# Outer quarters of the tokens first, halves that run ahead, GpSimd in the norm, and two queues for the lane loads

**Trace summary.** One profiled execution on the slowest core, in us unless ns is written; L12 is line 12 of the kernel. 1 busy time (PEld: TensorE's weight loads), 2 busy tenths in 40 slices (PEclk: granted clock), 3 DMA queues, 4 the chain that ended last, 5 costly groups with the idle time before them and its releaser, 6 DMA issues. The chain is left out here.

```text
span 269.4 us, 3378 instructions
## 1 busy us (share of the span) xinstructions
PE 217.3 (81%) x867; PEld 143.6 (53%) x867; DVE 205.4 (76%) x882; ACT 139.6 (52%) x254; POOL 36.4 (13%) x29
## 2 busy tenths in 40 slices
PE   7920675947786778827799999899999999999974
PEld 3620443634544456412464686566666776667742
DVE  3855899989999998888879569875687857776753
ACT  3240335295655533950473884755666656565640
POOL 7000000000000000029001000053230301110422
PEclk9995586898799999975999999999999999999987
DMA  5055399320111121000000000000000000000001
GB/s 200 0 162 103 59 386 375 105 62 31 51 38 58 33 60 47 0 0 4 0 0 0 0 2 1 0 1 0 0 2 0 0 2 8 33 1 0 2 0 39
DMA packets 9798, 12.57 MB, mean 47 GB/s; under 512 B 1180, under 2 KB 8604, under 8 KB 9524
## 3 DMA queue, kind: packets, MB, share of 16 engines
q1 hardware_dynamic: 9604, 11.83, 14.2%
q10 hardware_dynamic: 176, 0.54, 0.5%
HBM read 8.50 MB, written 3.80 MB: 46 GB/s over the span
## 5 line engine op out<-in xcount | busy, mean ns | idle before, releaser
L1108 PE MATMUL bank<-ring,c 128*128 128x256 f32 (+2 forms) x80 | 28.6, 444 | 34.1 <-DVE ring L824 34.1
L995 DVE TENSOR_TENSOR act<-silu,bank 128x512 f32<-128x512 f32 x42 | 28.8, 687 | 29.8 <-ACT silu L692 29.0
L692 ACT ACTIVATE silu<-bank 128x512 f32<-128x512 f32 x42 | 25.0, 598 | 34.9 <-PE bank L1198 34.9
L586 ACT ACTIVATE K<-bank,c 128x256 f16<-128x256 f32 (+2 forms) x40 | 17.6, 509 | 47.5 <-PE bank L1109 47.5
L824 DVE TENSOR_TENSOR_SCAN ring<-mring,ring,Dk 128x32 f32<-128x32 f32 x141 | 40.1, 285 | 1.4 <-DMA Dk<-dist_dram 1.4
L1108 PEld LDWEIGHTS bank<-ring,c 128*128 128x128 f32 x80 | 15.6, 220 | 44.4 <-DVE ring L824 30.4
L1196 PE MATMUL bank<-xT_hi,gu_hi 128*128 128x512 f32 x84 | 36.3, 432 | 0.3 <-DVE act L995 0.3
L1198 PE MATMUL bank<-xT_hi,gu_lo 128*128 128x512 f32 x84 | 33.3, 397 | 0.0
L1197 PE MATMUL bank<-xT_lo,gu_hi 128*128 128x512 f32 x84 | 33.2, 395 | 0.0
L816 DVE TENSOR_TENSOR mring<-ring 128x32 f32<-128x32 f32 x142 | 27.3, 192 | 5.9
L1008 DVE TENSOR_TENSOR act_lo<-act,act_hi 128x512 fp32r<-128x512 f32 x42 | 30.9, 736 | 0.9 <-issue 0.7
(11 more groups left out here) (177 smaller groups left out, 376.0 us busy)
## 6 DMA issues: line engine op xcount, KB each, us to landing
gu_w<-w_gu SPq DMA_DIRECT2D x1, 2688.0 KB, 11.2
sign_dram<-K SPq DMA_DIRECT2D x16, 128.0 KB, 1.7
dn_w<-w_down SPq DMA_DIRECT2D x1, 1344.0 KB, 14.8
dist_dram<-DT SPq DMA_DIRECT2D x4, 256.0 KB, 2.4
Dk<-dist_dram SPq DMA_DIRECT2D x8, 128.0 KB
masks<-sign_dram SPq DMA_DIRECT2D x15, 64.0 KB
x<-x_tok SPq DMA_DIRECT2D x1, 512.0 KB, 4.5
ctxT<-ctx_t ACTq DMA_DIRECT2D x1, 512.0 KB, 4.7
```

Of the source, the lines that this page charges most:

```text
L586: nc.scalar.activation(K[:, t + 1 + plane:t + 1 + plane + n, :, plane], bank[group % 4][:, plane * ROWS:plane * ROWS + n * LANE_COLS].rear ...
L692: nc.scalar.activation(silu[:, v % 2, :], bank[v % 2][:], ACT.Silu).then_inc(silu_ready, 1)
L995: product = nc.vector.tensor_tensor(out=act[:, v % 2, :], in0=silu[:, v % 2, :], in1=bank[2 + v % 2][:], op=ALU.mult)
L1108: mm(dst, ident, left, start=True, stop=False)
```

**Starting point.**

| what | us |
|---|---|
| median of 3 runs (271.49 to 272.37) | 272.24 |
| profiled execution, its own time | 271.17 |
| profiled execution, span | 269.4 |
| VectorE busy in the span | 205.4 (76%) |
| TensorE matmuls busy in the span | 217.3 (81%) |
| ScalarE busy in the span | 139.6 (52%) |
| GpSimd busy in the span | 36.4 (13%) |
| first norm's last product ends | 10.76 |
| store of one part of the distances (256 KB), issue to landing, median of 4 | 2.4 |
| first scan of the sweep starts | 22.76 |

**Reference program.**

```python
D = sqrt(max(aa + bb - 2 * small @ large.T, 0))   # small: context, large: layernorm(x)
R[i, j] = D[i, j] + min(R[i-1, j], R[i, j-1], R[i-1, j-1])
# the path goes back from R[-1, -1]; a tie goes to the diagonal, then up, then left
expanded[j] += context[i]                         # for each (i, j) on the path
x = x + tanh(g_xattn) * expanded
x = x + tanh(g_ffn) * moe(layernorm(x))
```

**Modification.** The host lays the tokens out by quarters 0, 3, 1, 2, so that the first half of the tiles holds the two outer quarters and the second the two middle ones; the reversed copy now reverses within a half. `x` is loaded in two halves, and norm, transposes, dots and roots run half by half; GpSimd makes the normalised tiles of the middle half. The matmuls that put the context's lengths into a part's bank are spread between the dots. The stores are cut in three pieces (near quarter, middle half, outer quarter) for each direction. Lanes 0, 1, 2 and 4 are loaded from ScalarE's queue, the others from SyncE's. Later, GpSimd's product that makes `exit2` is cut into two instructions that reorder the quarters, ScalarE's reversal of the path goes by halves, and the column tables and the host's output follow the new order.

```diff
 RING = 4 * GROUP
 SKEW = LAG * (LANES - 1)
 STEPS = P + SKEW
+QUARTER = ROWS // 4
+NEAR, MIDDLE, OUTER = range(3)
+ON_ACT = (0, 1, 2, 4)
 STARTS = [*range(0, P, GROUP), P, P + 4, P + 8, P + 12, STEPS]
...
             return g * D_PROBLEM + c * P + i
-        def dist_store(part):
-            h, direction = part // DIRS, part % DIRS
-            dst = bass.AP(dist_dram.tensor, dist_at(direction * BATCH, h * P, 0), [[P, P], [D_PROBLEM, BATCH], [1, P]])
-            return dst, DT[:, part, :, :]
+        def dist_store(piece, direction):
+            first, at, count, half = ((0, 0, QUARTER, 0), (0, QUARTER, P, 1), (QUARTER, 3 * QUARTER, QUARTER, 0))[piece]
+            dst = bass.AP(dist_dram.tensor, dist_at(direction * BATCH, at, 0), [[P, count], [D_PROBLEM, BATCH], [1, P]])
+            return dst, DT[first:first + count, half * DIRS + direction, :, :]
+        def piece_of(lane):
+            return (NEAR, MIDDLE, MIDDLE, OUTER)[lane * LANE_COLS // QUARTER]
         def lanes_load(lane):
...
         @block.sync
         def _(sp):
-            sp.dma_start(x[:], x_tok).then_inc(x_in, 16)
+            for h in range(HALVES):
+                own = slice(h * BATCH, (h + 1) * BATCH)
+                sp.dma_start(x[:, own], x_tok[:, own]).then_inc(x_in[h], 16)
             sp.dma_start(c32[:], const32).then_inc(c32_in, 16)
             sp.dma_start(gin[:], gates).then_inc(gates_in, 16)
-            for part in range(HALVES * DIRS):
-                sp.wait_ge(dist_ready, part + 1)
-                sp.dma_start(*dist_store(part)).then_inc(dist_stored[part // DIRS], 16)
+            for piece in (NEAR, MIDDLE, OUTER):
+                for direction in range(DIRS):
+                    sp.wait_ge(dist_ready, (DIRS if piece == MIDDLE else 0) + direction + 1)
+                    sp.dma_start(*dist_store(piece, direction)).then_inc(dist_stored[piece], 16)
             sp.wait_ge(cleared, 2)
             for lane in range(LANES):
-                if lane * LANE_COLS % P == 0:
-                    sp.wait_ge(dist_stored[lane * LANE_COLS // P], 16 * DIRS)
-                sp.dma_start(*lanes_load(lane)).then_inc(lane_in[lane], 16)
+                if lane not in ON_ACT:
+                    sp.wait_ge(dist_stored[piece_of(lane)], 16 * DIRS)
+                    sp.dma_start(*lanes_load(lane)).then_inc(lane_in[lane], 16)
             sp.dma_start(xnT[meeting, 0, :], const_meet).then_inc(table_in, 16)
             for lane in range(LANES):
                 sp.wait_ge(lane_in[lane], 16)
...
+            pool.wait_ge(rstd_ready, 1)
+            for n in range(BATCH, TILES):
+                nc.gpsimd.tensor_scalar(xn[:, n, :], x[:, n, :], mv[:, n, 0:1], rstd[:, n:n + 1],
+                                        ALU.subtract, ALU.mult).then_inc(middle_xn_ready, 1)
             pool.wait_ge(up_label_ready, 1)
             pool.wait_ge(c16_in, 16)
             pool.wait_ge(labels_ready, 1)
...
                                     op=ALU.add).then_inc(upsum_ready, 1)
             pool.wait_ge(upsum_ready, 1)
             pool.wait_ge(copied, BLOCK + 1)
-            nc.gpsimd.tensor_tensor(out=exit2[:], in0=upsum[:], in1=signs[:, :, 0, :], op=ALU.mult).then_inc(exit_ready, 1)
+            for h, quarters in enumerate((slice(0, 4, 3), slice(1, 3))):
+                nc.gpsimd.tensor_tensor(out=exit2[:, :, h * P:(h + 1) * P].rearrange("p r (q c) -> p r q c", c=QUARTER),
+                                        in0=upsum[:].rearrange("p r (q c) -> p r q c", c=QUARTER)[:, :, quarters],
+                                        in1=signs[:, :, 0, :].rearrange("p r (q c) -> p r q c", c=QUARTER)[:, :, quarters],
+                                        op=ALU.mult).then_inc(exit_ready, 1)
             pool.wait_ge(x1_ready, HALVES)
             nc.gpsimd.memset(actor[32:ACTOR_PAD, :], 1.0).then_inc(actor_ones, 1)
...
             sc.wait_ge(cleared, 1)
             nc.scalar.activation(std[:], ones[:, 0:TILES], ACT.Sqrt).then_inc(act_step, 1)
             sc.wait_ge(act_step, 1)
+            def deviation(h):
+                own = slice(h * BATCH, (h + 1) * BATCH)
+                sc.wait_ge(var_ready, h + 1)
+                nc.scalar.activation(std[:, own], var[:, own], ACT.Sqrt).then_inc(std_ready, 1)
+            def straight(h):
+                sc.wait_ge(xnT_psum, BATCH * (h + 1))
+                nc.scalar.activation(xnT[:, 0, h * 512:(h + 1) * 512], bank[h][:], ACT.Copy, scale=-2.0).then_inc(xnT_ready, 1)
+            def root(part):
+                sc.wait_ge(sqdist_ready, BATCH * (part + 1))
+                nc.scalar.activation(DT[:, part], DT[:, part], ACT.Sqrt).then_inc(dist_ready, 1)
+            deviation(0)
             sc.wait_ge(ctx_in, 16)
             for direction in range(DIRS):
                 own = slice(direction * 512, (direction + 1) * 512)
                 nc.scalar.activation(ctxsq[:, own], ctxT[:, own], ACT.Square).then_inc(ctxsq_ready, 1)
-            sc.wait_ge(var_ready, 1)
-            nc.scalar.activation(std[:], var[:], ACT.Sqrt).then_inc(std_ready, 1)
-            for h in range(HALVES):
-                sc.wait_ge(xnT_psum, BATCH * (h + 1))
-                if h:
-                    sc.wait_ge(turned_ready, 1)
-                nc.scalar.activation(xnT[:, 0, h * 512:(h + 1) * 512], bank[h][:], ACT.Copy, scale=-2.0).then_inc(xnT_ready, 1)
-            for part in range(HALVES * DIRS):
-                sc.wait_ge(sqdist_ready, BATCH * (part + 1))
-                nc.scalar.activation(DT[:, part], DT[:, part], ACT.Sqrt).then_inc(dist_ready, 1)
+            deviation(1)
+            straight(0)
+            root(0)
+            straight(1)
+            for part in range(1, HALVES * DIRS):
+                root(part)
+            def load_lanes(lanes):
+                for lane in lanes:
+                    sc.wait_ge(dist_stored[piece_of(lane)], 16 * DIRS)
+                    sc.dma_start(*lanes_load(lane)).then_inc(lane_in[lane], 16)
+            sc.wait_ge(cleared, 2)
+            load_lanes([lane for lane in ON_ACT if piece_of(lane) == NEAR])
             def sign_group(group):
                 n, t = group_len(group), STARTS[group]
             nc.scalar.activation(minus[:], ident, ACT.Copy, scale=-1.0).then_inc(minus_ready, 1)
             nc.scalar.activation(minus_r[:], ident, ACT.Copy, scale=-1.0).then_inc(minus_ready, 1)
+            load_lanes([lane for lane in ON_ACT if piece_of(lane) != NEAR])
             sc.wait_ge(cleared, 3)
             for group in range(FIRST_TURN):
                 sign_group(group)
...
                 nc.scalar.activation(path[0:P // 2, r, :], traced[0:P // 2, r, :], ACT.Copy).then_inc(path_ready, 1)
-                nc.scalar.activation(path[P // 2:P, r, :], traced[P // 2:P, r, ::-1], ACT.Copy).then_inc(path_ready, 1)
+                nc.scalar.activation(path[P // 2:P, r, :].rearrange("p (h c) -> p h c", c=P),
+                                     traced[P // 2:P, r].rearrange("p (h c) -> p h c", c=P)[:, :, ::-1], ACT.Copy).then_inc(path_ready, 1)
             def roots(h):
                 tiles = slice(h * BATCH, (h + 1) * BATCH)
...
-            def moments(src, tiles, var_sem):
+            def sums(src, tiles):
                 for n in tiles:
                     nc.vector.bn_stats(stats[:, n, :], src[:, n, :]).then_inc(dve_step, 1)
                 steps[0] += len(tiles)
                 dve.wait_ge(dve_step, steps[0])
+            def means(tiles, var_sem):
                 for n in tiles:
                     nc.vector.bn_aggr(mv[:, n, :], stats[:, n, :]).then_inc(dve_step, 1)
                 steps[0] += len(tiles)
                 own = slice(tiles[0], tiles[-1] + 1)
                 nc.vector.tensor_scalar(var[:, own], mv[:, own, 1], 1e-5, None, ALU.add).then_inc(var_sem, 1)
+            def inverse(tiles):
+                own = slice(tiles[0], tiles[-1] + 1)
+                return nc.vector.reciprocal(rstd[:, own], std[:, own])
+            def lengths(tiles):
+                own = slice(tiles[0], tiles[-1] + 1)
+                link(nc.vector.tensor_tensor(out=square[:, own], in0=rstd[:, own], in1=rstd[:, own], op=ALU.mult))
+                nc.vector.scalar_tensor_tensor(out=bb[:, own], in0=mv[:, own, 1], scalar=float(DIM), in1=square[:, own],
+                                               op0=ALU.mult, op1=ALU.mult).then_inc(bb_ready, 1)
+            def turned(h):
+                dve.wait_ge(xnT_psum, BATCH * (h + 1))
+                nc.vector.tensor_scalar(xnT[:, 1, h * 512:(h + 1) * 512].rearrange("p (b c) -> p b c", b=BATCH),
+                                        bank[h][:].rearrange("p (b c) -> p b c", b=BATCH)[:, :, ::-1],
+                                        -2.0, None, ALU.mult).then_inc(turned_ready, 1)
             def normed(src, tiles, out_sem):
-                own = slice(tiles[0], tiles[-1] + 1)
-                link(nc.vector.reciprocal(rstd[:, own], std[:, own]))
-                if out_sem is xn_ready:
```

(108 more changed lines are left out.)

**Forecast.** Until the sweep, one chain was taken to bound the kernel: norm, transpose, dots, roots, stores, lane 0's load. About 1.2 us from an earlier lane 0 plus 1.2 from two queues made 2.4 us: 269.8 us, range 268.7 to 271.4.

**Outcome.** Slower: a run takes 0.71% more time than it did.

The changed kernel took 273.96 us (median of 8 runs, 272.62 to 274.71) against 272.0 for the kernel before on the same chip: a ratio of 1.0071, 95% interval 1.0044 to 1.0098. The forecast was 269.8 with a range up to 271.4, so it was wrong in size and in sign. The profiled execution took 273.47, its span 271.4 against 269.4.

The account below looks back on a forecast made before the run.

Parts of the forecast that it names:

- when lane 0 lands: Start of the sweep: lane 0 issued about 1.0 us earlier, landing 4 to 4.7 us later as before; about 1.2 us gained.
- two queues should take most of that away; I count 1.2: Lane loads: two issuing queues remove most of the 1.4 us that scans wait behind lanes 1 to 7; 1.2 us gained.
- the fourth root's end at 17.0: Distance chain before the lane loads: the last root ends at 17.0 against 17.55, two late lots of length matmuls included.
- the issue waited for all four roots: Scalar engine before the sweep: it issues lanes 0 and 1 only after all four roots.
- GpSimd's product, now split in two: Behind the sweep: the product had ended 2.0 us ahead of its reader, so splitting it was charged nothing.
- All that follows the sweep hangs on its end: Behind the sweep: what is gained up to the sweep's end should be kept.
- The rival that I named: Product in quarters over 6 us, or GpSimd's norm delaying roots while stores slow lanes: 273 us; chance of slower 0.07.

**Why the prediction was wrong.**

**The main cause.** The sweep's end follows the last of the eight lanes, not the first: from the first scan that needs lane 7 to the sweep's end it was 70.91 to 70.94 us in the kernel before, the changed kernel and all six variants. The eight lane loads run as one stream of 91 to 99 GB/s, on one queue and on two, and in the changed kernel this stream is held up behind lanes 0 and 1: lanes 2 to 5 need the middle half of the tokens, which now comes last, and lanes 6 and 7 are sent behind them. Before, lanes 0 to 3 all needed the first half alone, whose roots were done at 15.47, and went out in a row. The middle half's last root ended 1.16 us later than the last root before (18.71 against 17.55); its store was issued 1.17 us later (18.74 against 17.57) and took 3.8 us to land instead of 2.8, beside the two lanes that had been sent ahead. Lane 2 was issued at 22.6 instead of 19.43. Its scan started at 26.53 instead of 25.48, lane 7's at 33.56 instead of 32.09, and the sweep ended at 104.49 instead of 103.00. That is 1.49 of the 2.0 us that the span grew by. The earlier start, 22.25 against 22.76, bought nothing, because the sweep caught up with its data: the waits behind lane 0 grew from 1.4 to 3.3 us. The prediction counted when lane 0 lands and put the later lanes' wait for the middle half at nothing.

**The step that failed first: "two queues should take most of that away; I count 1.2".** I divided the 7.28 us of eight issues on one queue by eight, took the 0.9 us for a cost of issuing, and expected a second queue to remove most of the 1.4 us that the sweep waits for lanes 1 to 7. The trace of the kernel before shows two paces instead: its first five issues began 0.6 to 0.8 us apart, the last two 1.4. The limit was the stream. With the two queues alone on the kernel before, all eight issues had begun by 21.5 us instead of 24.0, but the stretch from 24 to 31 us moved 91 GB/s at a busy share of 0.60 of the transfer engines, against 94 GB/s at 0.58 with one queue; the first scan came 1.80 us later, since two lanes now shared the stream, and the kernel took 274.2 us against 271.57. There this term had the wrong sign. In the changed kernel the second queue cost little: all lanes on ScalarE's queue ended the sweep 0.39 us earlier, no more than traces of the same code differ by (0.44). The Trainium skill's page "DMA: Bandwidth & Descriptors" says in "Issuing engines are not separate DMA queues" that transfers started by different engines run on the same 16 transfer engines and interleave, and that a second issuer saves issue time alone. The traces agree, by the two rates above.

**The mis-sized term: "the fourth root's end at 17.0".** From it the prediction had lane 0 issued about 1.0 us earlier and 1.2 us gained. The root ended at 18.71, lane 0 was issued 0.10 us later than before, and the gain of the first scan was 0.51. The first half's norm ended at 8.55 instead of 7.8, and its first dots, at half of 9.82 + 2.05, near 10.85 instead of 9.7. GpSimd took 3.12 us for four tiles, VectorE 1.11 for the other four. Then the last length matmuls, 1.02 us, stood in front of the last dots. With the two late lots of length matmuls left out, the fourth root came 0.75 us earlier and the sweep ended 0.55 earlier. The other 0.41 of the root's 1.16 us stayed; in that run TensorE waited 0.64 us for the last tile of GpSimd's norm, which fits, but no run moved that norm. If the ratio of 0.55 to 0.75 holds for the whole 1.16 us, the later root explains about 0.85 of the 1.49 (an estimate); how the rest divides between the slower store and the slower pace of the lanes behind it stays open.

**What was right.** Lane 0 landed 4.1 us after its issue (4 to 4.7 forecast), the issue waited for all four roots, and GpSimd's product, now split in two, ended 2.25 us ahead of its reader, so that it cost nothing. "All that follows the sweep hangs on its end" held too, in the wrong direction. The rival that I named, stores that slow the lanes and GpSimd's norm that holds up the roots, then 273 us, was near what happened, though here the lanes slowed a store; slower had a chance of only 0.07.

**What the wait for the middle half costs is not settled.** In the changed kernel six of eight lanes are held until 22.6 us by it, and this looks like the whole cause in the timeline. With every lane reading the near quarter, so that none waits, and the lanes on two queues, the sweep ended 0.75 us earlier; with all lanes on ScalarE's queue, taking the wait away ended it no earlier (104.80 against 104.10, of which 0.44 is a later start of the roots), because the loads then run among the stores. The stream needs the stores out of the way as much as it needs their data: with the lanes on SyncE's queue behind all stores, these landed within 2.7 us instead of 4.4, but the lanes were late, and the kernel took 275.31 us against 271.57.

**The rest of the loss lies behind the sweep.** About 0.37 us is a wait for a map matmul, seen in the traces of the changed kernel and its five variants, and neither in the old kernel's nor in its variant with two queues; its cause was not tried. 0.2 us belongs to a stretch in the experts with TensorE at half clock (granted 0.50 from 162 to 164 us, 1.00 before), which differs from run to run: the variant with two queues on the old kernel lost 1.0 us there.

**What to carry to other kernels.**

Where consumers take pieces of one transfer stream in turn, look at the rate of the stream and at when its last needed byte can be sent; an earlier first piece gains nothing if the last one comes later. When issues on one queue spread out, compare the bytes moved with the interval before taking the issue for the limit, because a second queue may then only make two pieces arrive together, both late, as it did on the old kernel here. Running one half ahead is paid by the other half, so follow the last half's chain engine by engine, with the matmuls that were moved in between.

**What the runs showed of the hardware.**

The lane loads, 128 KB each in rows of 512 bytes to 8 partitions, moved at 91 to 99 GB/s at a mean busy share of 0.57 to 0.60 of the 16 transfer engines, on one queue and on two; the stores of the same data, rows of 512 bytes from 128 partitions, ran at 226 to 289 GB/s in half-microsecond slices of the kernel before. The Trainium skill's page "DMA: Bandwidth & Descriptors" says in "Why a DMA increments its semaphore by 16 and not by 1" that a transfer uses the largest number of engines up to 16 that divides the slowest dimension of both sides. That would be 8 of 16 for these loads and 16 for the stores. The busy share near a half fits, but no run here loaded the lanes in another shape, so this is not shown.

GpSimd needed 0.78 us for a 128x128 product with two scalars for each partition (3.12 for four), against 0.28 on VectorE (1.11 for four).
